# A decoder layer: scores in four 32-row groups two units ahead, y summed by DMA, the first batch projected alone

### What does this kernel compute?

```python
x = x + attn(layernorm(x), Wq, Wk, Wv, Wo)            # x: (4, 256, 256) f32
x = x + ssm(ctx, z=layernorm(x), ...)                 # ctx: (4, 256, 128), 256 channels, 16 states
x = x + ffn(layernorm(x), wq_gate, s_gate, ...)       # integer weights, hidden 704

def attn(h):                                          # 32 query heads, 8 key/value heads of 64
    q, k, v = h @ Wq.T, h @ Wk.T, h @ Wv.T            # by heads
    q, k = (a * cos + rotate_half(a) * sin for a in (q, k))
    p = softmax(where(causal, q @ k.T / 8, -inf))     # 4 query heads share a key head
    return (p @ v) @ Wo.T

def ssm(ctx, z):
    u = silu(conv4(in_proj(ctx)) + conv_b)
    dt_lo, B, C = split(x_proj @ u)
    delta = softplus(dt_proj @ dt_lo + b)
    # for each of the 16 states n, over 256 steps:
    #   s = s * exp(delta * A[n]) + delta * u * B[n];  y += s * C[n]
    return (y + D * u) * silu(z)
```

### Which lines change?

- Scores: four groups of 32 rows, one for each query head, each half of a head a product of its own. q is read where the rotation leaves it; the keys are copied four times by DMA into a ring of six, and the first head's keys come from a projection with repeated weights.
- The scores of unit u + 2 are taken in unit u, q is projected four units ahead, the output projection comes two units late.
- The rotation is one multiplication of 1024 elements by a joint table, and one addition on GpSimd.
- y is summed by a DMA that accumulates, in place of a GpSimd addition.
- The reciprocals are replicated by products with a broadcast operand; the widening on ScalarE is gone.
- x is loaded, normalised and turned batch by batch, the first before the loop, the others in it; the convolutions are all on VectorE.

The diff, cut to its core:

```diff
+LAG = 2
...
+SCANS = [0] * 3 + [1] * 26 + [2] * 3
+
+
+def mid_fill(u):
+
+
+    if u == -2:
+        return ("v", 0)
+    if u >= 0 and u % KG == 0 and u // KG + 1 < GROUPS:
+        return ("k", u // KG + 1)
+    if u >= 0 and u % KG == 2 and u // KG + 1 < GROUPS:
+        return ("v", u // KG + 1)
+    if u % KVH == 3 and u // KVH + 1 < B:
+        return ("x", u // KVH + 1)
+    return None
...
-        def move_q(queue, u, heads, landed):
-
-            r = ROPE_AT["q", u]
-            queue.wait_ge(rope_add, r + 1)
-            if u >= 2:
-                queue.wait_ge(score_done, 3 * (u - 1))
-            for h in heads:
-                for c in range(2):
-                    to = (h % 2) * HD + c * HALF
-                    queue.dma_start(qt[to:to + HALF, u % 2, h // 2, :], rc[h * HALF:(h + 1) * HALF, r % 2, c, :]
...
+            def move_k(j, i):
+
+                n = KG * j + i
+                sp.wait_ge(rope_add, ROPE_AT["k", j] + 1)
+                if n >= RING:
+                    sp.wait_ge(score_done, GRP * (n - RING + 1))
+                for h in range(GRP):
+                    sp.dma_start(kt[h * HALF:(h + 1) * HALF, n % RING, :, :], rk[i * HALF:(i + 1) * HALF, :, :]
+                                 ).then_inc(k_in[i], 16)
...
 
                 pool.wait_ge(hc_done, v + 1)
-                pool.wait_ge(state_free, v + 1)
-                nc.gpsimd.tensor_tensor(y[:, v % 2, :], y[:, v % 2, :], state[:, v % 2, :], ALU.add
-                                        ).then_inc(state_free, 1)
-
+                if v >= 2:
+                    pool.wait_ge(y_in[v % 2], 16 * (v // 2))
+                nc.gpsimd.dma_start(y[:, v % 2, :], state[:, v % 2, :], accum_op=ALU.add).then_inc(y_in[v % 2], 16)
...
-            def widen(u):
-
-                act.wait_ge(rinv_done, u + 1)
-                if u >= 1:
-                    act.wait_ge(rep_done, u)
-                nc.scalar.activation(rwide[:], rinv[:, u % 2, :].rearrange("p (c k) -> p c k", k=1).to_broadcast(
-                    [P, 2 * GRP, HD]), ACT.Copy).then_inc(wide_done, 1)
...
             def rope(f):
 
-                r, ps = ROPE_AT[f], ps_p[:, fill_bank(f), :].rearrange("p (c s) -> p c s", c=2)
+                r = ROPE_AT[f]
+                src = ps_p[:, fill_bank(f), :].rearrange("p (o n) -> p o n", o=1).to_broadcast([P, 2, 2 * S])
+                table = tab[:].rearrange("p o c s -> p o (c s)")
                 dve.wait_ge(proj_done, FILL_AT[f] + 1)
                 if r >= 2:
-                    kind, i = ROPES[r - 2]
-                    if kind == "q":
-                        dve.wait_ge(q_sp[i % 2], 16 * q_moves * (i // 2 + 1))
-                        dve.wait_ge(q_pool[i % 2], 16 * q_moves * (i // 2 + 1))
-                    else:
-                        dve.wait_ge(k_sp[i % 2], 16 * k_moves * (i // 2 + 1))
-                        dve.wait_ge(k_pool[i % 2], 16 * k_moves * (i // 2 + 1))
-                if r >= 1:
-                    dve.wait_ge(rope_add, r)
+                    dve.wait_ge(rope_add, r - 1)
                 if f[0] == "q":
-                    nc.vector.tensor_tensor(rc[:, r % 2, :, :], ps, cos_s[:], ALU.mult).then_inc(rope_mul, 1)
-                    nc.vector.tensor_tensor(rs[:], ps[:, ::-1, :], sin_s[:], ALU.mult).then_inc(rope_mul, 1)
+                    nc.vector.tensor_tensor(tmp[:, r % 2, :, :], src, table, ALU.mult).then_inc(rope_mul, 1)
                 else:
-                    nc.vector.scalar_tensor_tensor(rc[:, r % 2, :, :], ps, HD ** 0.5, cos_s[:], ALU.mult, ALU.mult
+                    nc.vector.scalar_tensor_tensor(tmp[:, r % 2, :, :], src, HD ** 0.5, table, ALU.mult, ALU.mult
                                                    ).then_inc(rope_mul, 1)
-                    nc.vector.scalar_tensor_tensor(rs[:], ps[:, ::-1, :], HD ** 0.5, sin_s[:], ALU.mult, ALU.mult
-                                                   ).then_inc(rope_mul, 1)
 
...
 
                 todo = scans(u)
+                if u + 3 < UNITS:
+                    rope(("q", u + 3))
+                if -1 <= u < UNITS - 1:
+                    reciprocals(u + 1)
+                if u >= KVH + 2 and u % KVH == 2:
+                    add_attention(u // KVH - 1)
                 if u + 2 < UNITS:
-                    rope(("q", u + 2))
-                if u:
-                    scale_attn(u - 1)
-                if u + 1 < UNITS:
-                    negmax(u + 1)
-                if u in (2 * KVH, 3 * KVH):
-                    add_attention(u // KVH - 2)
-                if u == UNITS - KVH // 2:
-                    add_attention(LAST - 1)
+                    negmax(u + 2)
+                if u == 0:
+                    dt_bias(0, 0)
+                    dt_bias(0, 1)
+                if u == 3:
+                    softplus_second(1)
                 for v in todo[:1]:
                     drive(v)
+                if u >= 0 and u % KG == 0 and u // KG + 1 < GROUPS:
+                    rope(("k", u // KG + 1))
+                for v in todo[:1]:
                     scan(v)
-                if u % KG == 1 and u // KG + 1 < GROUPS:
-                    rope(("k", u // KG + 1))
-                if u + 1 < UNITS:
-                    reciprocals(u + 1)
+                if u == 0:
+                    dt_bias(1, 0)
+                if u >= 0:
+                    scale_attn(u)
+                if u == 0:
+                    dt_bias(1, 1)
                 for v in todo[:1]:
                     times_c(v)
                 for v in todo[1:]:
                     drive(v)
                     scan(v)
                     times_c(v)
-                if u < 4:
-                    prepare_scan(u)
-                if u == 10:
+                if u == -2:
+                    convolve(1)
...
             def scores(u):
 
-                r, j = u % 2, u // KG
-                pe.wait_ge(q_sp[r], 16 * q_moves * (u // 2 + 1))
-                pe.wait_ge(q_pool[r], 16 * q_moves * (u // 2 + 1))
-                pe.wait_ge(k_in[j % 2], 16 * (j // 2 + 1))
-
-                def dot(bank, col, h, t, keys, start=False):
-
-                    lo = (h % 2) * HD
-                    return nc.tensor.matmul(ps_s[:, bank, col:col + keys],
-                                            qt[lo:lo + HD, r, h // 2, t * P:(t + 1) * P],
-                                            kt[lo:lo + HD, j % 2, u % KG, 0:keys], start=start, stop=False)
-
-                def mask(bank):
-
-                    if bank == 0:
-                        o, m = ps_s[:, 0, :], mask_diag[:]
-                    else:
-                        o = ps_s[:, bank, :].rearrange("p (h t k) -> p h t k", h=2, t=TB)[:, :, 1, :]
-                        m = mask_diag[:, 0:2 * P].rearrange("p (h k) -> p h k", h=2)
-                    nc.tensor.matmul(o, ident_b[:], m, start=False, stop=True).then_inc(score_done, 1)
-
+                r, i = u % 2, u % KG
+                pe.wait_ge(rope_add, ROPE_AT["q", u] + 1)
+                if u:
+                    pe.wait_ge(k_in[i], 16 * GRP * (u // KG + (1 if i else 0)))
                 if u == 0:
                     pe.wait_ge(inp_sb, 2 * EB)
+                    pe.wait_ge(consts, 9)
                 else:
                     pe.wait_ge(exp_done, u * 8)
-
-                dot(1, 0, 0, 1, S, start=True)
-                dot(0, P, 1, 0, P, start=True)
-                dot(0, 3 * P, 3, 0, P).then_inc(even_done, 1)
-                dot(2, 0, 1, 1, S, start=True)
-                dot(1, S, 2, 1, S)
-                dot(2, S, 3, 1, S)
-                pe.wait_ge(even_done, u + 1)
-                dot(0, 0, 0, 0, P)
-                dot(0, 2 * P, 2, 0, P)
-                mask(2)
-                mask(1)
-                mask(0)
-
-
-            place = [0, 2, 1, 3]
-
-            def transpose_p(u, fill):
+                for t in (1, 0):
+                    lo, keys = (0, S) if t else (S, P)
+                    for c in range(2):
+                        for h in range(GRP):
+                            a, z = h * HALF, (h + 1) * HALF
+                            nc.tensor.matmul(ps_s[:, h, lo:lo + keys], rq[a:z, r, c, t * P:(t + 1) * P],
+                                             kt[a:z, u % RING, c, 0:keys], start=(t == 1 and c == 0), stop=False,
+                                             tile_position=(a, 0))
+                for h in range(GRP):
+                    nc.tensor.matmul(ps_s[:, h, P:S + P], ident_b[:], mask_diag[:], start=False, stop=True
+                                     ).then_inc(score_done, 1)
+
...
             def replicate(u):
 
-                pe.wait_ge(wide_done, u + 1)
-                pe.wait_ge(pt_copied, u * 3 + 2)
+                pe.wait_ge(rinv_done, u + 1)
+                pe.wait_ge(pt_copied, u * 3 + 3)
                 for pair in range(GRP // 2):
                     for t in range(TB):
-                        c = t * GRP + 2 * pair
```

(185 more changed lines are left out.)

742 lines of the change are left out of this document (330 added, 412 removed).

### What does the profiler show before the change?

One profiled execution on the slowest core, in us unless ns is written; L12 is line 12 of the kernel. 1 busy time (PEld: TensorE's weight loads), 2 busy tenths in 40 slices (PEclk: granted clock), 3 DMA queues, 4 the chain that ended last, 5 costly groups with the idle time before them and its releaser, 6 DMA issues.

```text
span 486.8 us, 7703 instructions
## 1 busy us (share of the span) xinstructions
PE 405.3 (83%) x2604; PEld 318.1 (65%) x2636; DVE 373.2 (77%) x485; ACT 271.2 (56%) x779; POOL 237.5 (49%) x266
## 2 busy tenths in 40 slices
PE   3759887888584999997899999989998982689996
PEld 1543766666373787875687787778887862357774
DVE  2783357789989789989888898896888998655431
ACT  1415597476474567763766676775565755052321
POOL 1880244256655476775548477564845834201000
PEclk9977799889897999999899999999999986779999
DMA  9536324453261325314131431422143120000000
GB/s 224 95 76 138 77 47 128 133 167 108 46 172 51 109 57 177 115 39 129 46 108 39 137 110 44 139 81 64 41 133 110 26 84 1 1 0 23 22 23 22
DMA packets 50599, 40.64 MB, mean 83 GB/s; under 512 B 32280, under 2 KB 42720, under 8 KB 50560
## 3 DMA queue, kind: packets, MB, share of 16 engines
q1 hardware_dynamic: 39328, 33.43, 24.2%
q0 software_dynamic: 5120, 5.25, 4.8%
q10 hardware_dynamic: 6112, 1.47, 1.4%
HBM read 26.36 MB, written 1.18 MB: 57 GB/s over the span
## 4 chain that ended last, share of the span: by engine, by line
PE 41%; DVE 19%; issue 13%; POOL 11%; ACT 7%; DMA 5%; SPq 3%; DVEq 0%; ACTq 0%; POOLq 0%
PE ps_p L1035 7%; PE ps_s L1048 6%; PE ps_p L1148 5%; PE ps_p L1250 5%; PE ps_s L1235 4%; POOL rc L422 4%; DVE state L800 4%; PE ps_r L1102 4%; DVE nmax L718 4%; DVE state L793 3%; POOL y L428 3%; PE ps_o L1130 3%; ACT prob L499 3%; DMA kt<-kt 2%; SPq L265 2%
## 5 line engine op out<-in xcount | busy, mean ns | idle before, releaser
L499 ACT ACTIVATE prob<-ps_s,nmax 128x256 f32<-128x256 f32 (+1 forms) x256 | 104.9, 446 | 48.4 <-DVE nmax L718 48.4
L428 POOL TENSOR_TENSOR y<-y,state 128x1024 f32<-128x1024 f32 x32 | 80.3, 2508 | 83.4 <-DVE state L806 83.3
L422 POOL TENSOR_TENSOR rc<-rc,rs 128x512 f32<-128x512 f32 x40 | 56.9, 1422 | 77.0 <-DVE rs L706 49.1
L800 DVE TENSOR_TENSOR_SCAN state<-decay,state 128x1024 f32<-128x1024 f32 x32 | 79.4, 2483 | 2.3 <-ACT decay L525 1.2
L505 ACT ACTIVATE pt<-ps_r 128x512 f32<-128x512 f32 x96 | 53.8, 593 | 46.0 <-PE ps_r L1102 42.3
L1035 PE MATMUL ps_p<-xt_all,wq 128*128 128x256 f32 x256 | 70.2, 421 | 9.2 <-DVE rs L710 6.4
L718 DVE TENSOR_REDUCE nmax<-ps_s 128x2 f32<-128x512 f32 (+1 forms) x96 | 60.3, 683 | 18.2 <-PE ps_s L1059 18.2
L265 POOL DMA_DIRECT2D qt<-rc x128 | 63.6, 502 | 12.0 <-POOL rc L422 9.1
L1148 PE MATMUL ps_p<-wo,attn_t 128*128 128x256 f32 x256 | 63.4, 397 | 7.2 <-DVE x L823 4.1
L1035 PEld LDWEIGHTS ps_p<-xt_all,wq 128*128 128x128 f32 x256 | 50.5, 208 | 23.3 <-DVE rs L710 8.3
L1102 PE MATMUL ps_r<-ident,prob 128*128 128x128 f32 x384 | 54.0, 278 | 12.8 <-ACT pt L505 11.2
(11 more groups left out here) (111 smaller groups left out, 539.1 us busy)
## 6 DMA issues: line engine op xcount, KB each, us to landing
bc<-bc_scratch SPq DMA_DIRECT2D x32, 512.0 KB, 4.7
qt<-rc SPq DMA_DIRECT2D x128, 32.0 KB, 2.0
qt<-rc POOLq DMA_DIRECT2D x128, 32.0 KB, 1.7
kt<-kt SPq DMA_DIRECT2D x8, 256.0 KB, 3.0
wo<-wo_t SPq DMA_DIRECT2D x1, 2048.0 KB, 9.0
wq<-wqkv_t SPq DMA_DIRECT2D x24, 64.0 KB, 2.5
xs<-x SPq DMA_DIRECT2D x1, 1024.0 KB, 7.8
kt<-rc SPq DMA_DIRECT2D x32, 32.0 KB, 2.0
```

Of the source, the lines that this page charges most:

```text
L422: nc.gpsimd.tensor_tensor(rc[:, r % 2, :, :], rc[:, r % 2, :, :], rs[:], ALU.add).then_inc(rope_add, 1)
L428: nc.gpsimd.tensor_tensor(y[:, v % 2, :], y[:, v % 2, :], state[:, v % 2, :], ALU.add).then_inc(state_free, 1)
L499: nc.scalar.activation(o, i, ACT.Exp, bias=nmax[:, r, c:c + 1], accum_out=rsum[:, r, GRP + head:GRP + head + 1]).then_inc(exp_done, 1)
L800: nc.vector.tensor_tensor_scan(state[:, v % 2, :], decay[:, v % 2, :], state[:, v % 2, :], 0.0, ALU.mult, ALU.add).then_inc(decay_free, 1)
```

### What were the times without the change?

| | before |
|---|---|
| time, median of 3 | 487.46 us |
| span of the profiled execution | 486.8 us |
| TensorE busy | 405.3 us (83%), 2604 instructions |
| VectorE busy | 373.2 us (77%), 485 |
| ScalarE busy | 271.2 us (56%), 779 |
| GpSimd busy | 237.5 us (49%), 266 |
| DMA | 40.64 MB, 50599 packets |
| chain that ended last | PE 41%, DVE 19%, issue 13%, POOL 11%, ACT 7%, DMA 5% |

### What happened to the run time?

New time over old: 0.976, so faster.

The kernel after takes 475.33 us, the median of 4 runs (474.41 to 476.31), against 487.05 us for the kernel before (486.0 to 488.21) in the same runs: a ratio of 0.976, with a 95% interval of 0.974 to 0.979. The profiled executions span 472.5 and 486.8 us. That is 14.3 us apart, a little more than the medians; the profiled execution of after was the fastest of its four.

What follows compares the result with a forecast made beforehand. The prediction took TensorE to bound the middle of the loop (92.30 us busy in 100). It summed 487.5 - 12 (head) - 23 (loop) + 1.5 (y's DMA), with 10 us held back, to 464 us, 446 to 482 in 8 of 10 cases.

Steps and rivals of the forecast that it cites:

- the GpSimd addition: In the loop, VectorE loses a contending GpSimd addition (drive 1.57 us); VectorE sets the pace only in the last three units.
- a second unit of lead for the softmax: In the loop, a softmax has a whole unit more to finish, so most waits go; no separate size given.
- The head: Before the loop, one batch of four is prepared before the first projection: first transposes at about 40 us, 12 us earlier.
- The scores: TensorE in the loop: twice the instructions over 32 rows, loads 2.7 us if serial; 0.5 us more a unit.
- the strongest way to slower: TensorE: 32-row products hardly overlap, loads run serially, 2.5 us more a unit, 522 us in all; slower given 0.10.
- The replication of the reciprocals: TensorE in the loop: 8 full products in place of 4 transposes of 0.15 us each, about 0.4 us more.
- The loop: From first transposes to last scaled output: 10.7 us a unit, 342 us for 32 units, 23 us less.
- The end: Where the tail waits for the last y sum through a DMA: 1 or 2 us more, entered as 1.5.
- the tail: The feed-forward part after the loop: apart from the wait for y, it stays as before.
- 10 held back: Added to the sum: 10 us for new waits of the order within the unit.

### Why the prediction held in its number, and which step was wrong

The measured cause. The kernel became 2.4% faster mainly because y is no longer added on GpSimd. Taking that one part into the old kernel gave 476.8 us against 487.3, 10.5 of the 11.7 us of the whole change; taking it out of the new one gave 483.8 us, 8.5 us back. All the rest of the change together, the new kernel with y on GpSimd, is worth 3.1 us (ratio 0.993). The granted clock does not explain it: at a mean clock of 0.946 or 0.947 the new kernel took 474.4 and 474.8 us, and with y on GpSimd 483.5 and 483.8. In the middle, from 200 to 300 us, the same part is worth 4 us of TensorE's busy time in either kernel (92.30 to 96.42 in the old one, 95.96 to 99.96 in the new one). The mechanism stands in the timelines of the new kernel with the addition put back: a GpSimd addition of 1024 columns holds up the VectorE multiplication or scan beside it until it is through (1.22 us become 2.89, 2.29 become 4.31). VectorE is busy 348.8 us without the addition and 387.7 with it, in the same program; of those 39 us 8.5 reach the time, since VectorE is then 97.63 us busy in 100 in the middle and TensorE 95.96. In the old kernel GpSimd's queue had a part as well: its share of the chain that ended last fell from 11 to 5% when the addition was taken off it, and how the 10.5 us divide there was not measured.

Step by step:

- The time, 464 us with a range of 446 to 482, held the measured 475.3, but at half of the forecast gain: 11.7 us for 23.5.
- The step that failed was to price the GpSimd addition at nothing. I wrote that VectorE loses a contending addition, read the drive's (du times B) 1.57 us beside it, and then let VectorE set the pace only in the last three units. The average of 1.57 us hid two kinds, from 200 to 300 us seven drives of 1.22 us and two of 2.81, both begun under an addition of y with the rotation's addition right behind it; and VectorE was 89.5 us busy in 100, within 3 us of TensorE. The runs make it the main term, 8.5 us in the new kernel and 10.5 in the old one.
- The step I put in its place failed too: a second unit of lead for the softmax was to remove most of TensorE's waits. With one unit of lead the new kernel takes 475.8 us against 475.3, the same within the noise, and TensorE is 99.89 us busy in 100 in place of 99.96.
- The head: forecast 12 us at the first transposes, measured 8.4 (51.72 to 43.32). With x loaded and turned whole at the start the median was 4.5 us higher, not clear of the noise. The head did not get through: at unit 4 the new kernel was 1 us behind the old. TensorE waited 4.5 and 3.6 us for q weights that had come late. By the program, the old kernel also does no output projection in its first eight units, and the new one starts them at unit 2; no run took that apart.
- The scores were forecast 0.5 us a unit dearer. They cost the same, 1.59 us for 32 products against 1.61 for 16; the weight loads did not run serially (1.36 us a unit for 32, 1.35 for 16). The forecast took 85 ns for a load, busy time over count, but the same row had 186 ns for the mean of one, so the loads overlapped already. The replication of the reciprocals was forecast at 0.4 us more and took 0.49 (9.8 us for nine units, 5.4 before). So the strongest way to slower, row groups that hardly overlap, did not happen.
- The loop: forecast 342 us from the first transposes to the last scaled output, measured 350.2 (43.32 to 393.52), against 365.8 before. Up to unit 30 it was better than forecast, 34.8 us ahead of the old kernel.
- The end was mis-sized most. I allowed 1 to 2 us for y's last transfer. From the last scaled output to the use of y it took 2.1 us before and 11.5 after, 9.4 us more; the last unit alone took 19.4 us (374.1 to 393.5) where it took 8.7. Six scans were left for three units in which TensorE had little to do, and two transfers of y stood in the chain with 8.82 and 4.55 us. With three of the scans moved into the middle, y's transfers issued ahead of the rotation, and the loads of q weights and of B and C ahead of the key moves, the kernel took 465.8 us, 9.5 us less. In that run's trace y is used 12.9 us earlier than in the new kernel: 8.8 us of lead stand at unit 4 already, ahead of any moved scan, 14.6 us are lost in the middle, 4.9 for each unit that takes two scans, and 18.6 us are won behind unit 24.

So the sum of the profiled spans is -8.4 for the head, -15.6 for the loop, +9.4 from there to the use of y and +0.3 for the tail: -14.3 us. The forecast was -12, -23, +1.5, and +10 held back. The 10 us were a margin and not a reading; that they came out near the 9.4 us of an end that the forecast had not seen was luck. Right in direction and range, it was right for another reason than the one it gave.

What stays open: how the 3.1 us of the rest divide. Spreading the output projections, the rotation in one instruction, and q read in place were not run alone. Nor was the new order of the queues without the moved scans, nor each of its two parts.

### What carries over to other kernels?

When two engines stand within a few per cent of each other, a mean duration that is longer than the same operation elsewhere is a cost of its own: look at single instances beside the neighbour's timeline before it is set to zero. Compare how far two kernels are at the same piece of work, unit by unit; a lead that grows to 34.8 us in 30 units and is 14.6 us when y is used tells more than the end time. Work that is put off to the end has to be done there by one engine alone, but moving it earlier has a price too, here 4.9 us for each scan moved, against 18.6 us less from unit 24 to the use of y. It pays only when the queues that feed it are in an order that lets it start: a shift of three scans cost 13 us with the old order, and with the new one the kernel gained 9.5. And a run that changes an order and a place at once has to be read stage by stage, since here 8.8 of 12.9 us of its lead stood ahead of the first moved scan.

### What did the runs show of the hardware?

- An f32 addition of 128x1024 on GpSimd takes 2.35 us, and 3.3 us when VectorE was first. Of two VectorE operations with two SBUF inputs that started beside it, a multiplication of 1.22 us ended 1.08 us after GpSimd did, and a scan of 2.29 us 2.14 us after.
- The accumulating DMA of 512 KB from SBUF into SBUF held VectorE up nowhere in the middle of the new kernel: multiplications of du by B of 1.21 to 1.22 us and scans of 2.29 us throughout, with the DMA share at 0.57 in place of 0.28. It costs GpSimd 0.87 us to issue; at the end of the loop one took 4.55 us alone and one 8.82 us when a load of 1 MB was issued 0.3 us ahead of it.
- Thirty-two f32 products over 32 rows in four row groups take 1.59 us, as sixteen over 64 rows in two groups did (1.58 us).
